# A vision-transformer tower: norms with an early square-root table, lag attention on VectorE alone, and its weights read back head by head

## The chip, the cores and the metric

One NeuronCore of a Trainium2 chip runs the whole network as one program. The metric is device time of one execution in microseconds (us). TensorE appears in the profile as PE (matmuls) and PEld (its weight loads), VectorE as DVE, ScalarE as ACT, GpSimd as POOL, and SyncE, which only starts transfers, as SP.

## The reference, cut to what matters

The input is 32 images; each becomes S = 65 positions of D = 256 channels. Four layers follow, each a normalised attention and a normalised feed-forward part. Three pieces of it matter here.

```python
def _layernorm(x, axis=-1, eps=1e-05):          # ahead of every part
    return (x - mean) / jnp.sqrt(var + eps)
# layer 1's attention normalises its already normalised input once more
xn = (x - mu) / jnp.sqrt(var + 1e-05) * ln_gamma + ln_beta
# layer 2's attention: 16 heads of 16 channels, 32 lags
strain = disp_win - disp[:, :, :, None, :]       # of each position against the 32 behind it
state  = (strain_for_state * cmask).sum(axis=3) / valid_counts
bond_act = gelu(strain @ w_strain + b_strain + state @ w_state_i + state_win @ w_state_j + rel_emb @ w_pos)
damage_act = gelu(strain @ w_damage + b_damage)
logits = bond_act @ w_bond_out - sigmoid(damage_act @ w_damage_out + b_damage_out) * 10.0
weights = jax.nn.softmax(jnp.where(cmask, logits, -jnp.inf), axis=-1)
out = jnp.einsum('bntd,bntde->bnte', weights, val_win) @ w_cproj + b_cproj
```

## The kernel before, in words

Activations lie with channels on the 128 partitions in two blocks (KC = 2) and the 32 x 65 = 2080 tokens in the free dimension. The parts run one after the other with a barrier of all engines between them; inside a part each engine has its own written-out list of instructions, and semaphores alone order the engines among each other. So the order of an engine's work is the order of its code.

**`layernorm`** (ten calls) works on NF = 5 tiles of 416 tokens. PE forms means (L103), DVE subtracts them (L175), ACT squares (L137), PE averages the squares, ACT takes the root (L143, whose table must be loaded first), DVE inverts (L183), PE spreads the result over the partitions into PSUM (L126), ACT copies it to SBUF (L150), POOL multiplies four tiles (L166) and DVE the last one (L185). With an affine part, ACT scales and shifts ten blocks after that (L158). Layer 1's attention is preceded by two such calls, the second of them on the first's output.

**`windows`** (lag attention) walks over NG = 8 groups of GS = 4 images. For each of 32 lags two sums are formed, one for the bond (L1814, a SCALAR_TENSOR_TENSOR on DVE) and one for the damage (TENSOR_TENSOR, L1766 on POOL for 26 lags, L1819 on DVE for six); ACT applies gelu to both at once (L1743); PE reduces four lags at a time to logits (a *quad*, L1634). Lags 0 to 15 of the order gather in PSUM banks 0 to 3 (half 0), the others in banks 4 to 7 (half 1). Twelve slots of `w_inner` hold sums that PE has not read yet. After a half, ACT takes a tanh of the damages (L1724) and DVE *combines* them with the bonds and the mask (L1778, L1782). PE turns the logits to positions (L1648), DVE *centres* them (row maximum and subtraction, L1789 and L1793), ACT takes the exponential (L1728), and the *normaliser* sums and inverts (L1800, L1802). SP writes the weights to a skewed array in DRAM. Between the lags of group g the inputs of group g+1 are *prepared*: displacement, turn, average, state, two strains and damage, each a step of PE and an eviction by ACT (`evict(x, 0)` to `evict(x, 6)`); the places of these in ACT's and DVE's lists are fixed by the lag number n.

**`windows_out`** is a loop of eight iterations of four images. Per image and per eight heads (a *unit*) PE transposes eight 65 x 65 blocks of weights (L1907), ACT copies them from PSUM (L1932), PE weighs the values with them (`head_outputs`, L1852), and DVE copies the result out (L1960). Values (L1895) stand at the start of an iteration, the projection (L1922) at its end; each iteration ends with a barrier. The weight matrix lies as position, position, head, so that one head's block is read with a stride of 16 numbers.

Of the kernel before, what the change touches and what calls it, by code (L numbers as in the profile page):

```python
# [24 lines left out]
KC = D // 128  # L25
# [45 lines left out]
def layernorm(nc, k, src, dst, affine=None, loads=None):  # L71

    sums, variance, spread = k.ps[0:2], k.ps[2:4], k.ps[4:6]
    Q = FT // 4
    k.norms += 1  # L80
    with ExitStack() as st:
# [6 lines left out]
        RB = sb("ln_rstd", [128, 2, FT])  # L88
        block = st.enter_context(nc.Block())
# [8 lines left out]
        def _(pe):  # L98
# [9 lines left out]
            for t in range(NF + 1):  # L108
# [11 lines left out]
                if t >= 1:  # L120
                    u = t - 1
                    pe.wait_ge(k.inverted, u + 1)
                    if u >= 2:
                        pe.wait_ge(k.copied, u - 1)
                    for b in range(4):
                        mm = nc.tensor.matmul(spread[u % 2][:, b * Q:(b + 1) * Q], k.PICK[:, b, :], RS[:, u % 2, :],  # L126
                                              start=True, stop=True)
                    mm.then_inc(k.spread, 1)

        @block.scalar  # L130
        def _(act):
            for t in range(NF + 2):
# [5 lines left out]
                if 1 <= t <= NF:  # L138
                    u = t - 1
                    act.wait_ge(k.varied, u + 1)  # L140
                    if u >= 2:
                        act.wait_ge(k.inverted, u - 1)
                    nc.scalar.activation(SD[:, u % 2], variance[u % 2][:, 0:Q], ACT.Sqrt,  # L143
                                         bias=k.EPS[:, 0:1]).then_inc(k.rooted, 1)
                if t >= 2:
# [4 lines left out]
                    nc.scalar.activation(RB[:, u % 2], spread[u % 2][:, 0:FT], ACT.Copy).then_inc(k.copied, 1)  # L150
            if affine:
                for t in range(NF):
                    if t < NF - 1:
                        act.wait_ge(k.normed, t + 1)
                    else:
                        act.wait_ge(k.multiplied, 1)
                    for c in range(KC):
                        nc.scalar.activation(dst[:, c, cols[t]], dst[:, c, cols[t]], ACT.Identity,  # L158
                                             scale=affine[:, c:c + 1],
                                             bias=affine[:, KC + c:KC + c + 1]).then_inc(k.shifted, 1)  # L160

        @block.gpsimd
        def _(pool):
            for t in range(NF - 1):
# [6 lines left out]
        def _(dve):  # L171
            for t in range(NF + 1):
# [11 lines left out]
            dve.wait_ge(k.copied, NF)  # L184
            nc.vector.tensor_tensor(dst[:, :, cols[NF - 1]], XC[:, NF - 1],  # L185
                                    RB[:, (NF - 1) % 2].unsqueeze(1).to_broadcast([128, KC, FT]),
                                    ALU.mult).then_inc(k.multiplied, 1)
# [3 lines left out]
def tokens(nc, k):  # L191

    with ExitStack() as st:
# [20 lines left out]
        def _(pool):  # L214
# [8 lines left out]
            nc.gpsimd.memset(k.EPS[:, 6:7], 0.25 - SMAGIC).then_inc(k.consts, 1)  # L223
            nc.gpsimd.memset(k.ZEROS[:, :], 0.0).then_inc(k.consts, 1)
# [27 lines left out]
        def _(dve):  # L252
            nc.vector.memset(k.PICK[:, :, :], 0.0).then_inc(k.copied, 1)
            dve.wait_ge(k.copied, 1)
            for b in range(4):
                nc.vector.memset(k.PICK[32 * b:32 * b + 1, b, :], 1.0).then_inc(k.copied, 1)
# [4 lines left out]

# [1259 lines left out]
def windows(nc, k, skewed):  # L1521
# [8 lines left out]
    ON_DVE = [4, 9, 14, 19, 24, 29]  # L1530
    NPOOL = LAGS - len(ON_DVE)
    PREP = 7
    with ExitStack() as st:
# [10 lines left out]
        WS = sb("w_weights", [S, GS, LAGS, HEADS])  # L1544
        MX = sb("w_max", [S, 2, HEADS])
        HB = sb("w_half_biases", [128, 2])
        P = k.A2W
# [16 lines left out]
        def pool_adds_before(n):  # L1564
            return n - sum(i < n for i in ON_DVE)

# [3 lines left out]
        def _(pe):  # L1570
            def disp(x):
                if x >= 2:
                    pe.wait_ge(k.combined, 2 * x - 2)
# [23 lines left out]
            def state(x):  # L1597
                pe.wait_ge(k.evicted, done(x, 2))
                if x >= 1:
                    pe.wait_ge(k.combined, 2 * x - 1)  # L1600
                for m in range(KC):
                    mm = nc.tensor.matmul(k.ps[m][:, 0:GT], P["state"], MD[:, m, :], start=True, stop=True)
                mm.then_inc(k.filled, 1)

            def strains(x):
                pe.wait_ge(k.evicted, done(x, 3))
                for to, w, wx in ((2, "strain", "wj"), (0, "nstrain", "wi")):
                    for m in range(KC):
                        nc.tensor.matmul(k.ps[to + m][:, 0:GT], P[w], DP[:, m, :], start=True, stop=False)
                        mm = nc.tensor.matmul(k.ps[to + m][:, 0:GT], P[wx], ST[:, m, :], start=False, stop=True)  # L1610
                    mm.then_inc(k.filled, 1)

            def damage(x):
                pe.wait_ge(k.evicted, done(x, 4))
                for m in range(KC):
                    mm = nc.tensor.matmul(k.ps[2 + m][:, 0:GT], P["wdam"], DP[:, m, :], start=True, stop=True)
                mm.then_inc(k.filled, 1)

            def zeros(half, first):

                for bank in range(4 * half, 4 * half + 4):
                    mm = nc.tensor.matmul(k.ps[bank][:, 0:GT], k.ZEROB[:, 0:128], k.ZEROB[:, 0:GT], start=first, stop=not first)
                return mm

            def quad(g, j):
# [11 lines left out]
                if i == 3:  # L1637
                    mm = zeros(half, False)
# [16 lines left out]
            strains(0)  # L1655
            damage(0)
            for g in range(NG):
                x = g + 1
                more = x < NG
                pe.wait_ge(k.evicted, done(g, 6))  # L1660
                zeros(0, True)
                quad(g, 0)
                if g:
                    to_positions(g - 1, 0)
                    to_positions(g - 1, 1)
                if more:
                    disp(x)
                quad(g, 1)
# [3 lines left out]
                if more:  # L1672
                    turn(x)
                quad(g, 2)
                if more:
                    average(x)
                quad(g, 3)
                if g:
                    pe.wait_ge(k.shifted, GS * g)
                    pe.wait_ge(k.combined, 2 * g)  # L1680
                if more:
                    pe.wait_ge(k.evicted, done(x, 2))
                zeros(1, True)
                quad(g, 4)
                if more:
                    state(x)
                quad(g, 5)
                if more:
                    strains(x)
                quad(g, 6)  # L1690
                if more:
                    damage(x)
                quad(g, 7)
# [4 lines left out]
        def _(act):  # L1698
            def evict(x, i):
# [8 lines left out]
                elif i == 3:  # L1708
                    done_ = nc.scalar.activation(ST[:, :, :], banks(0), ACT.Identity, bias=k.A2B[:, 2:3])
                elif i == 4:  # L1710
                    done_ = nc.scalar.activation(whole(ASs, x), banks(2), ACT.Copy)
                elif i == 5:
                    done_ = nc.scalar.activation(whole(BSs, x), banks(0), ACT.Identity, bias=k.A2B[:, 3:4])  # L1713
                else:
                    nc.scalar.activation(whole(ADs, x), banks(2), ACT.Copy)
                    done_ = nc.scalar.activation(whole(BDs, x), banks(2), ACT.Identity, scale=-1.0, bias=k.A2B[:, 4:5])  # L1716
                done_.then_inc(k.evicted, 1)

            def damages(g, half):

                act.wait_ge(k.bonded, QUADS * g + 4 * half + 4)
                if g or half:
                    act.wait_ge(k.multiplied, 2 * g + half)
# [8 lines left out]
            act.wait_ge(k.offset, 2)  # L1732
            for g in range(NG):
                x = g + 1
                after = {8: [0], 10: [1], 13: [2], 23: [3], 26: [4], 27: [5], 30: [6]} if x < NG else {}
                for n in range(LAGS):
                    inner = U[:, (LAGS * g + n) % SLOTS].rearrange("p a r s -> p (a r) s")[:, :, 0:S - LAG[n]]
                    act.wait_ge(k.added, LAGS * g + n + 1)
                    if n in ON_DVE:
                        act.wait_ge(k.gated, len(ON_DVE) * g + ON_DVE.index(n) + 1)  # L1740
                    else:
                        act.wait_ge(k.subtracted, NPOOL * g + pool_adds_before(n) + 1)
                    nc.scalar.activation(inner, inner, ACT.Gelu).then_inc(k.gelu0, 1)  # L1743
                    if n == 2 and g:
# [3 lines left out]
                    if n == 18:  # L1748
# [5 lines left out]

        @block.gpsimd
        def _(pool):
            for g in range(NG):
                pool.wait_ge(k.evicted, done(g, 6))
                for n, lag in enumerate(LAG):
                    if n in ON_DVE:  # L1760
                        continue
                    at = QUADS * g + n // 4
                    if at >= 3:
                        pool.wait_ge(k.bonded, at - 2)
                    w = S - lag
                    nc.gpsimd.tensor_tensor(U[:, (LAGS * g + n) % SLOTS, 1, :, 0:w], ADs[:, g % 2, :, 0:w], BDs[:, g % 2, :, lag:S],  # L1766
                                            ALU.add).then_inc(k.subtracted, 1)

        @block.vector
        def _(dve):  # L1770
            def combine(g, half):
# [6 lines left out]
                nc.vector.scalar_tensor_tensor(lg, SIG[:, :, :], -5.0, banks(4 * half), ALU.mult, ALU.add).then_inc(k.multiplied, 1)  # L1778
                dve.wait_ge(k.multiplied, i + 1)
                lg = lg.rearrange("p m (b s) -> p (m b) s", s=S)  # L1780
                mask = k.LMASK[:, half].unsqueeze(1).to_broadcast([128, R, S])
                nc.vector.scalar_tensor_tensor(lg, lg, HB[:, 1:2], mask, ALU.add, ALU.add).then_inc(k.combined, 1)  # L1782

            def centre(g, s):
# [8 lines left out]
                nc.vector.tensor_tensor(WS[:, s].rearrange("p j (m h) -> p m j h", m=KC), got,  # L1793
# [821 lines left out]
```

## Time and profile before

| | |
|---|---|
| three runs | 2990.62, 3003.61 and 3003.66 us, median 3003.61 us |
| profiled execution | 2995.11 us, of which the span is 2993.3 us |
| mean granted TensorE clock | 0.869 |
| busy: PE, DVE, ACT, POOL | 2361.6, 1603.4, 1253.8, 910.5 us |

The span is the time from the first to the last recorded instruction. A granted clock of 1.00 is 2.4 GHz, 0.50 is 1.2 GHz, and a mean in between says that a stretch had both. Since the parts don't overlap, a stretch of the trace belongs to one part, and a part's time is what can be gained or lost there.

### The profile page before, as it was taken

What the parts mean: (1) busy time and instruction counts of PE and PEld (TensorE: products, weight loads), DVE (VectorE), ACT (ScalarE), POOL (GpSimd) and SP (SyncE); (2) the same over time, 40 slices, a digit from 0 to 9 for tenths busy, and PEclk for the clock granted to TensorE, in tenths of its full rate; (3) what the DMA queues carried; (4) which work ended last, traced back from release to release, by engine and by line L of the source; (5) the groups of instructions that cost most, each with busy time, mean ns of one, the idle gap of its engine ahead of it and who ended that gap; (6) DMA issues with size and microseconds to landing.
All of it is one profiled execution on the core that took longest, in us unless ns stands there. A gap on an engine that the chain in (4) does not pass through costs nothing. (4 is left out here: it accounts for less than half of the span.)

```text
span 2993.3 us, 47324 instructions
## 1 busy us (share of the span) xinstructions
PE 2361.6 (79%) x18590; PEld 1761.0 (59%) x18590; DVE 1603.4 (54%) x2771; ACT 1253.8 (42%) x2216; POOL 910.5 (30%) x687
## 2 busy tenths in 40 slices
PE   7889898787899998399975676766884497899665
PEld 6777776443688886288863555544662143676443
DVE  1777776487456564111123888885336523699201
ACT  2676675343555553111112677772111012455222
POOL 1666774101100001400013768680001001687212
PEclk9999998899999998599986888886666698899687
DMA  5000000570000001345531000001110000000054
GB/s 186 1 1 1 2 1 1 156 175 1 1 2 1 2 2 44 124 164 181 171 114 36 1 15 8 15 15 37 43 43 0 4 1 0 1 2 2 20 171 148
DMA packets 59733, 141.96 MB, mean 47 GB/s; under 512 B 8986, under 2 KB 42044, under 8 KB 55692
## 3 DMA queue, kind: packets, MB, share of 16 engines
q1 hardware_dynamic: 54732, 126.41, 13.9%
q0 software_dynamic: 4800, 12.79, 1.3%
q8 instruction: 137, 2.24, 0.3%
q14 instruction: 64, 0.52, 0.1%
HBM read 96.57 MB, written 42.60 MB: 46 GB/s over the span
## 5 line engine op out<-in xcount | busy, mean ns | idle before, releaser
L166 POOL TENSOR_TENSOR normed_x<-ln_centred,ln_rstd 128x832 f32<-128x832 f32 x40 | 78.0, 1949 | 1216.2 <-ACT ln_rstd L150 1216.2
L1766 POOL TENSOR_TENSOR w_inner<-w_ad,w_bd 128x520 f32<-128x520 f32 (+12 forms) x208 | 272.4, 1345 | 124.5 <-ACT w_bd L1716 90.4
L1634 PE MATMUL banks<-w_inner,attn_logit_weights 128*32 128x220 f32 (+25 forms) x2048 | 147.9, 420 | 113.8 <-ACT w_inner L1743 113.6
L1743 ACT ACTIVATE w_inner<-w_inner 128x1040 f32<-128x1040 f32 (+31 forms) x256 | 210.7, 867 | 60.9 <-DVE w_inner L1814 23.3
L1814 DVE SCALAR_TENSOR_TENSOR w_inner<-w_as,pos_term,w_bs 128x520 f32<-128x520 f32 (+31 forms) x256 | 210.3, 871 | 24.8 <-ACT w_bs L1713 24.8
L287 PE MATMUL banks<-normed_x,weights_a 128*128 128x260 f32 x768 | 210.0, 400 | 7.9 <-PEq L188 7.9
L368 PE MATMUL banks<-normed_x,weights_a 128*128 128x260 f32 x768 | 196.4, 401 | 3.7 <-PEq L188 3.7
L1634 PEld LDWEIGHTS banks<-w_inner,attn_logit_weights 128*32 128x32 f32 x2048 | 104.4, 133 | 144.7 <-ACT w_inner L1743 133.0
L1459 DVE TENSOR_TENSOR tile_hidden<-tile_act,banks 128x256 f32<-128x256 f32 x96 | 40.5, 421 | 275.7 <-ACT tile_act L1337 275.7
L1491 POOL DMA_INDIRECT token_gathered<-expert_rows_out,route_rows_int x51 | 48.1, 944 | 415.9 <-DMA expert_rows_out<-tile_out 401.0
L1272 PE MATMUL banks<-tile_x,weights_b 128*128 128x256 f32 x600 | 146.7, 395 | 19.8 <-issue 19.8
L368 PEld LDWEIGHTS banks<-normed_x,weights_a 128*128 128x128 f32 x768 | 142.5, 195 | 26.8 <-issue 3.8
L287 PEld LDWEIGHTS banks<-normed_x,weights_a 128*128 128x128 f32 x768 | 133.9, 193 | 25.0 <-issue 8.0
L1272 PEld LDWEIGHTS banks<-tile_x,weights_b 128*128 128x128 f32 x600 | 116.2, 197 | 42.0 <-issue 26.1
L529 POOL TENSOR_SCALAR a_qk<-a_moved 128x520 f32<-128x520 f32 x64 | 128.0, 2001 | 40.6 <-DVE a_moved L579 37.5
L1337 ACT ACTIVATE tile_act<-banks 128x256 f32<-128x256 f32 x96 | 36.8, 383 | 228.3 <-PE banks L1272 228.3
L529 POOL TENSOR_SCALAR a_out<-a_out_moved 128x260 f32<-128x260 f32 x64 | 88.4, 1381 | 86.5 <-DVE a_out_moved L598 84.1
L2028 PE MATMUL banks<-normed_x,weights_a 128*128 128x416 f32 x160 | 64.5, 527 | 63.2 <-PEq L2014 63.2
L137 ACT ACTIVATE ln_squares<-ln_centred 128x832 f32<-128x832 f32 x50 | 44.8, 897 | 155.8 <-DVE ln_centred L175 155.8
L1932 ACT ACTIVATE wo_weights_t<-banks 65x520 f32<-65x520 f32 x64 | 38.4, 599 | 162.4 <-PE banks L1907 162.4
L2262 POOL TENSOR_TENSOR a_probs<-a_probs,a_sum 65x520 f32<-65x520 f32 x64 | 92.8, 1450 | 35.5 <-DVE a_sum L2292 35.5
L103 PE MATMUL banks<-residual,mean_weights 128*128 128x416 f32 x160 | 75.2, 609 | 31.1 <-PEq L2085 15.7
(337 smaller groups left out, 5632.7 us busy)
## 6 DMA issues: line engine op xcount, KB each, us to landing
weights_b<-in_experts SPq DMA_DIRECT2D x16, 1536.0 KB, 7.2
skewed_weights<-weights_b SPq DMA_DIRECT2D x8, 1576.2 KB
weights_third<-in_experts SPq DMA_DIRECT2D x8, 1536.0 KB, 7.1
tile_rows<-expert_rows_in SPq DMA_DIRECT2D x40, 256.0 KB, 7.1
expert_rows_out<-tile_out SPq DMA_DIRECT2D x40, 256.0 KB, 5.8
wo_weights<-skewed_weights SPq DMA_DIRECT2D x32, 264.1 KB
weights_b<-in_experts SPq DMA_DIRECT2D x11, 641.0 KB, 4.6
patches<-in_patches SPq DMA_DIRECT2D x8, 768.0 KB, 10.4
```

What stands on the lines that cost most here:

```text
L103: mm = nc.tensor.matmul(sums[t % 2][:, 0:FT], k.MEAN[:, :], src[:, c, cols[t]], start=(c == 0), stop=(c == KC - 1))
L166: nc.gpsimd.tensor_tensor(dst[:, :, cols[t]], XC[:, t], RB[:, t % 2].unsqueeze(1).to_broadcast([128, KC, FT]), ALU.mult).then_inc(k.normed, 1)
L287: mm = nc.tensor.matmul(bank[:, 0:GT], k.WQKV[:, c, at:at + 128], k.XN[:, c, g * GT:(g + 1) * GT], start=(c == 0), stop=(c == KC - 1))
L368: mm = nc.tensor.matmul(lin[n % 2][:, r, 0:GT], k.WQKV[:, c, at:at + 128], k.XN[:, c, g * GT:(g + 1) * GT], start=(c == 0), stop=(c == KC ...
L529: return nc.gpsimd.tensor_scalar(dst, ap, MAGIC - CLIP, -MAGIC, ALU.max, ALU.add)
L1272: mm = nc.tensor.matmul(bank[:, v * TILE:(v + 1) * TILE], w[:, o:o + 128], XG[:, j % 2, x, :], start=(x == 0), stop=(x == KC - 1))
L1634: mm = nc.tensor.matmul(cols(k.ps[4 * half + 2 * kind + m])[rows32, :, lag:S], k.LOGW[:, kind, 24 - at:56 - at], rows(U[:, slot, kind], m) ...
L1743: nc.scalar.activation(inner, inner, ACT.Gelu).then_inc(k.gelu0, 1)
L1766: nc.gpsimd.tensor_tensor(U[:, (LAGS * g + n) % SLOTS, 1, :, 0:w], ADs[:, g % 2, :, 0:w], BDs[:, g % 2, :, lag:S], ALU.add).then_inc(k.sub ...
L1814: nc.vector.scalar_tensor_tensor(U[:, slot, 0, :, 0:w], ASs[:, g % 2, :, 0:w], k.POS[:, lag:lag + 1], BSs[:, g % 2, :, lag:S], ALU.add, AL ...
L2028: nc.tensor.matmul(k.ps[n % 3][:, 0:FT], k.F2W1[:, c, m * 128:(m + 1) * 128], k.XN[:, c, cols[t]], start=(c == 0), stop=(c == KC - 1))
L2262: nc.gpsimd.tensor_tensor(by_head(SM[:, u % 4]), by_head(SM[:, u % 4]), SUM[:, u % 2].unsqueeze(2).to_broadcast([S, 8, S]), ALU.mult).then ...
```

## The change

**Norms.** A one-element square root (`ln_root`) opens ACT's list. The last two tiles, not the last one, are multiplied by DVE, which reads the spread result from PSUM; the copy of these two is gone. The spread is four matmuls over half the rows. The shifts of tiles 0 and 1 stand earlier in ACT's list. The two calls ahead of layer 1's attention become one, with scale 1 + eps and bias eps squared under the root.

**Lag attention.** DVE makes both sums of all 32 lags, POOL none. The preparation uses banks 6 and 7 for every step, in half 0 alone. Mask and bias are laid into PSUM by a matmul (`opened`), so that a combine is one instruction. The normaliser adds halves (five additions and a reciprocal). Places in the lists move: evictions after n = 6, 8, ..., 18, tanh of the half before after 3, exponential after 21, centring at 13, 14, 17 and 18, normaliser at 25. The weights lie as block, lag, head, and their transfers write runs half as long.

**Reading back.** The loop becomes one written-out sequence over 64 units. DVE's normalisation writes a second array by head (`wo_weights_by_head`), from which PE loads its blocks without stride. Copies of the output go from DVE to ACT; four weight loads are under way at a time.

```diff
@@ def layernorm(...)
-            for t in range(NF - 1):
+            for t in range(ON_POOL):
...
+            nc.scalar.activation(ROOT[:, :], k.EPS[:, 0:1], ACT.Sqrt)
...
+                dve.wait_ge(k.spread, t + 1)
+                nc.vector.tensor_tensor(halves(dst[:, :, cols[t]]), halves(XC[:, t]),
+                                        spread(t).unsqueeze(1).to_broadcast([128, KC, 2, 2 * Q]),
+                                        ALU.mult).then_inc(k.multiplied, 1)
@@ def windows(...)
+                if more:
+                    damage(x)
+                    pe.wait_ge(k.evicted, done(x, 6))
...
+                opened(1)
+                for j in range(4, QUADS):
+                    quad(g, j)
...
-                after = {8: [0], 10: [1], 13: [2], 23: [3], 26: [4], 27: [5], 30: [6]} if x < NG else {}
+                after = {6: [0], 8: [1], 10: [2], 12: [3], 14: [4], 16: [5], 18: [6]} if x < NG else {}
...
-                    if n == 15 and g:
+                    if n == 21 and g:
                         exponential(g - 1)
...
-                    if n in ON_DVE:
...
+                    if n == 0:
+                        dve.wait_ge(k.evicted, done(g, 6))
+                    nc.vector.tensor_tensor(U[:, slot, 1, :, 0:w], ADs[:, g % 2, :, 0:w], BDs[:, g % 2, :, lag:S],
+                                            ALU.add).then_inc(k.gated, 1)
...
-                        if n == 23:
+                        if n == 25:
                             normaliser(g - 1)
-                    if n == 20:
+                    if n == 27:
                         combine(g, 0)
@@ def windows_out(...)
+            def normalise(b):
+                wd = WD[:, b % RING].rearrange("p m (c h) -> p m h c", h=8)
...
+                for m in range(KC):
+                    done = nc.vector.tensor_tensor(WH[:, b % 2, m], wd[:, m], total[:, m].unsqueeze(2).to_broadcast([S, 8, S]), ALU.mult)
@@ the tower
-        layernorm(nc, k, k.H, k.XN)
-        layernorm(nc, k, k.XN, k.XN, k.A1LN)
+        layernorm(nc, k, k.H, k.XN, k.A1LN, twice=True)
```

On ACT, in the list of a middle group of `windows` before (`w_inner` are gelus of one lag, `w_weights` is the exponential, `w_tanh` the damages):

```order
L1743 ACTIVATE w_inner<-w_inner 128x16x50
L1728 ACT_TABLE_LOAD
L1728 ACTIVATE w_weights<-w_weights 65x2048
L1743 ACT_TABLE_LOAD
L1743 ACTIVATE w_inner<-w_inner 128x16x49
L1743 ACTIVATE w_inner<-w_inner 128x16x45
L1743 ACTIVATE w_inner<-w_inner 128x16x41
L1724 ACTIVATE w_tanh<-banks,w_half_biases 128x520
```

The same list now, from the gelu of width 49 on, the second one above:

```order
L1755 ACTIVATE w_inner<-w_inner 128x16x49
L1728 ACTIVATE w_bs<-banks,attn_biases 128x520
L1755 ACTIVATE w_inner<-w_inner 128x16x45
L1755 ACTIVATE w_inner<-w_inner 128x16x41
L1730 ACTIVATE w_ad<-banks 128x520
L1731 ACTIVATE w_bd<-banks,attn_biases 128x520
L1755 ACTIVATE w_inner<-w_inner 128x16x37
L1739 ACTIVATE w_tanh<-banks,w_half_biases 128x520
L1755 ACTIVATE w_inner<-w_inner 128x16x48
L1755 ACTIVATE w_inner<-w_inner 128x16x44
L1743 ACT_TABLE_LOAD
L1743 ACTIVATE w_weights<-w_weights 65x2048
```

The exponential stands behind the last eviction of the preparation and behind the tanh of half 0, no longer ahead of them.

On PE, at the end of an iteration of `windows_out` before (the weights' transposes are L1907, the weighing L1852, the projection L1922):

```order
L1895 MATMUL banks<-attn_val,wo_x 65x256 x8
L1907 MATMUL banks<-identity,wo_weights 65x65 x16
L1852 MATMUL banks<-wo_weights_t,wo_v 32x65 x8
L1907 MATMUL banks<-identity,wo_weights 65x65 x8
...
L1852 MATMUL banks<-wo_weights_t,wo_v 32x65 x16
L1922 MATMUL banks<-wo_out_t,attn_proj 128x260 x4
```

And in the middle of the written-out sequence now:

```order
L1908 MATMUL banks<-attn_val,normed_x 65x256 x2
L1919 MATMUL banks<-identity,wo_weights_by_head 65x65 x8
L1931 MATMUL banks<-wo_weights_t,wo_v 32x65 x8
L1919 MATMUL banks<-identity,wo_weights_by_head 65x65 x8
L1931 MATMUL banks<-wo_weights_t,wo_v 32x65 x8
L1940 MATMUL banks<-wo_out_t,attn_proj 128x260 x2
```

Values and half a projection stand between the units of single images, where before eight units in a row had neither.

## Rows read from the trace of the kernel before

**Rows 1.** The page's first line.

```profile
span 2993.3 us, 47324 instructions
```

**Rows 2.** Busy time of each engine by stretch: lag attention, reading back, layer 3's attention.

```profile
core 0: us, PE busy (x) PEld busy (x) DVE busy (x) ACT busy (x) POOL busy (x), PEclk, DMA share, GB/s
1887.00:1933.00 46.00, 34.08 (x339) 24.61 (x339) 38.59 (x48) 35.36 (x45) 34.51 (x26) 0.81 0.05 13
2052.70:2255.30 202.60, 174.11 (x1728) 129.72 (x1728) 75.54 (x184) 38.35 (x64) 1.80 (x1) 0.68 0.17 43
...
2741.00:2767.00 26.00, 22.30 (x291) 15.95 (x289) 24.25 (x50) 13.18 (x30) 19.30 (x15) 1.00 0.01 2
```

**Rows 3.** Timeline of the two norms ahead of layer 1's attention: start, length, instruction, [idle before].

```profile
721.48 0.30 PEld L103 LDWEIGHTS banks<-residual,mean_weights 128*128 128x128 f32 x2 [4.07 <-issue]
...
728.25 1.28 ACT L143 ACT_TABLE_LOAD   x1
...
742.05 1.97 DVE L185 TENSOR_TENSOR normed_x<-ln_centred,ln_rstd 128x832 f32<-128x832 f32 x1 [1.88 <-ACT ln_rstd L150]
...
763.88 6.34 ACT L158 ACTIVATE normed_x<-normed_x,attn_gamma_beta 128x416 f32<-128x416 f32 x10
...
771.30 3.97 PEld L287 LDWEIGHTS banks<-normed_x,weights_a 128*128 128x128 f32 x10 [8.04 <-issue]
```

**Rows 4.** Groups of instructions: busy us, mean ns of one, idle time before.

```profile
L175 DVE TENSOR_TENSOR ln_centred<-residual,banks 128x832 f32<-128x832 f32 x40 | 39.6, 991 | 85.6 <-PE banks L103 85.6
...
L1814 DVE SCALAR_TENSOR_TENSOR w_inner<-w_as,pos_term,w_bs 128x520 f32<-128x520 f32 (+31 forms) x256 | 210.3, 871 | 24.8 <-ACT w_bs L1713 24.8
...
L1743 ACT ACTIVATE w_inner<-w_inner 128x1040 f32<-128x1040 f32 (+31 forms) x256 | 210.7, 867 | 60.9 <-DVE w_inner L1814 23.3 <-DVE w_inner L1819 21.8 <-POOL w_inner L1766 15.1
...
L1800 DVE TENSOR_REDUCE attn_inverse_sums<-w_weights 65x64 f32<-65x2048 f32 x8 | 29.2, 3654 | 2.0 <-ACT w_weights L1728 2.0
```

**Rows 5.** Timeline of DVE in lag attention: the first sums, four late ones.

```profile
1653.47 5.23 DVE L1814 SCALAR_TENSOR_TENSOR w_inner<-w_as,pos_term,w_bs 128x520 f32<-128x520 f32 x5 [21.45 <-ACT w_bs L1713]
...
2027.58 0.51 DVE L1814 SCALAR_TENSOR_TENSOR w_inner<-w_as,pos_term,w_bs 128x376 f32<-128x376 f32 x1
2028.01 0.54 DVE L1819 TENSOR_TENSOR w_inner<-w_ad,w_bd 128x376 f32<-128x376 f32 x1
2028.47 2.44 DVE L1814 SCALAR_TENSOR_TENSOR w_inner<-w_as,pos_term,w_bs 128x344 f32<-128x344 f32 x5
...
2031.24 0.94 DVE L1814 SCALAR_TENSOR_TENSOR w_inner<-w_as,pos_term,w_bs 128x304 f32<-128x304 f32 x2
```

**Rows 6.** Timeline of POOL: the starts of groups 1 and 7.

```profile
1699.68 29.59 POOL L1766 TENSOR_TENSOR w_inner<-w_ad,w_bd 128x520 f32<-128x520 f32 x20 [9.23 <-ACT w_bd L1716]
...
1988.87 31.91 POOL L1766 TENSOR_TENSOR w_inner<-w_ad,w_bd 128x520 f32<-128x520 f32 x23 [9.92 <-ACT w_bd L1716]
```

**Rows 7.** Timeline of PE in one middle group: first quad, a later quad, the averages.

```profile
1947.85 3.53 PE L1634 MATMUL banks<-w_inner,attn_logit_weights 128*32 128x260 f32 x32 [4.08 <-ACT w_inner L1743]
...
1960.29 1.89 PE L1634 MATMUL banks<-w_inner,attn_logit_weights 128*32 128x252 f32 x32 [1.89 <-ACT w_inner L1743]
1962.11 2.00 PE L1593 MATMUL banks<-window_mean,w_disp_rows 65*128 65x65 f32 x16
```

**Rows 8.** Timeline of PE in the loop of `windows_out`: weighing, eight transposes, weighing.

```profile
2065.40 0.44 PE L1852 MATMUL banks<-wo_weights_t,wo_v 65*32 65x65 f32 x16
2065.76 1.11 PE L1907 MATMUL banks<-identity,wo_weights 65*65 65x65 f32 x8
2066.81 0.44 PE L1852 MATMUL banks<-wo_weights_t,wo_v 65*32 65x65 f32 x16
```

**Rows 9.** Timeline of PE in layer 3's attention, which transposes blocks without stride.

```profile
2639.80 1.14 PE L2161 MATMUL banks<-a_out_t,weights_a 128*128 128x260 f32 x4
2640.78 0.64 PE L2185 MATMUL banks<-identity,a_probs 65*65 65x65 f32 x8
2641.26 1.04 PE L2174 MATMUL banks<-a_keys,a_qk 128*65 128x260 f32 x4
```

More of the change, by code:

```diff
@@ L131, in _, with shift @@
         def _(act):
+            def shift(t):
+                if t < ON_POOL:
+                    act.wait_ge(k.normed, t + 1)
+                else:
+                    act.wait_ge(k.multiplied, t - ON_POOL + 1)
+                for c in range(KC):
+                    nc.scalar.activation(dst[:, c, cols[t]], dst[:, c, cols[t]], ACT.Identity, scale=affine[:, c:c + 1],
+                                         bias=affine[:, KC + c:KC + c + 1]).then_inc(k.shifted, 1)
+            nc.scalar.activation(ROOT[:, :], k.EPS[:, 0:1], ACT.Sqrt)
             for t in range(NF + 2):
@@ L149, in _ @@
                         act.wait_ge(k.normed, u - 1)
-                    nc.scalar.activation(RB[:, u % 2], spread[u % 2][:, 0:FT], ACT.Copy).then_inc(k.copied, 1)
+                    nc.scalar.activation(RB[:, u % 2].rearrange("p (a q) -> p a q", a=2), spread(u), ACT.Copy).then_inc(k.copied, 1)
+                if affine and t >= NF:
+                    shift(t - NF)
             if affine:
[L152 to L160, printed above, removed]
+                for t in range(2, NF):
+                    shift(t)
         @block.gpsimd
         def _(pool):
-            for t in range(NF - 1):
+            for t in range(ON_POOL):
                 pool.wait_ge(k.copied, t + 1)
@@ L1621, in zeros, with closed @@
+            def closed(half):
                 for bank in range(4 * half, 4 * half + 4):
-                    mm = nc.tensor.matmul(k.ps[bank][:, 0:GT], k.ZEROB[:, 0:128], k.ZEROB[:, 0:GT], start=first, stop=not first)
+                    mm = nc.tensor.matmul(k.ps[bank][:, 0:GT], k.ZEROB[:, 0:128], k.ZEROB[:, 0:GT], start=False, stop=True)
                 return mm
@@ L1666, in _ @@
                 if more:
-                    disp(x)
-                quad(g, 1)
+                    average(x)
+                    state(x)
+                quad(g, 2)
                 if g:
@@ L1672, in _ @@
                 if more:
-                    turn(x)
-                quad(g, 2)
+                    strain(x, 0)
+                    strain(x, 1)
+                quad(g, 3)
                 if more:
-                    average(x)
-                quad(g, 3)
+                    damage(x)
+                    pe.wait_ge(k.evicted, done(x, 6))
+                else:
+                    pe.wait_ge(k.evicted, done(g, 6))
                 if g:
                     pe.wait_ge(k.shifted, GS * g)
[L1680 to L1693, printed above, removed]
+                opened(1)
+                for j in range(4, QUADS):
+                    quad(g, j)
             for s in range(GS):
@@ L1777, in combine @@
                     dve.wait_ge(k.transposed, GS * g)
[L1778 to L1782, printed above, removed]
+                nc.vector.scalar_tensor_tensor(lg, SIG[:, :, :], -5.0, banks(4 * half), ALU.mult, ALU.add).then_inc(k.combined, 1)
             def centre(g, s):
@@ L1879, in _, with place, projection_of @@
+        def place(v):
+            return v // 2, v % 2
+        def projection_of(v):
+            g, r = (v - 11) // 8, (v - 11) % 8
+            return (g, r // 2) if 0 <= g < NG and r in (0, 2) else None
+        block = st.enter_context(nc.Block())
+        @block.gpsimd
+        def _(pool):
+            nc.gpsimd.memset(V32[:, :, :, :], 0.0).then_inc(k.padded, 1)
         @block.sync
         def _(sp):
[L1881 to L1884 removed]
@@ new lines, in weigh @@
+            def weigh(v):
+                b, c = place(v)
+                pe.wait_ge(k.copied, v + 1)
+                if c == 0:
+                    pe.wait_ge(k.values, b + 1)
+                if v >= 2:
+                    pe.wait_ge(k.out_moved, v - 1)
+                for h in (0, 2, 4, 6, 1, 3, 5, 7):
+                    r = 32 * (h // 2)
+                    mm = nc.tensor.matmul(PV[v % 2][r:r + 32, 0:S], V32[:, b % RING, 8 * c + h, :], PT[:, v % 2, h * S:(h + 1) * S],
+                                          start=(h % 2 == 0), stop=(h % 2 == 1))
+                mm.then_inc(k.weighted, 1)
```

315 lines of the change are left out of this document (160 added, 155 removed).

## The prediction

> **What bounds the kernel now.** The first line of the page gives the span [rows 1]: 2993.3 us of the profiled execution's 2995.11, so nearly all of the time can be read from the trace. That execution lies 8.5 us under the median of the runs shown, 3003.61. Since the parts run one after another, I read the table of busy time by stretch next [rows 2]. The reader should see two things there. In lag attention DVE, ACT, PE and POOL are each busy for 34 to 39 of 46 us: no engine is full, so the stretch is a ring of waits. In `windows_out` PE is busy for 174.11 of 202.60 us at a mean clock of 0.68, and nothing else is near: PE sets its time. Then the timelines. In the norms a table load lies between a square and the root that needs it, and one multiplication by DVE, then ten shifts, stand alone at the end [rows 3]. In lag attention POOL sits idle for 9 to 10 us at the start of each group [rows 6] while ACT evicts `w_bd`, the last prepared input; DVE's sums take 871 ns in the mean [rows 4] although one of 376 elements, taken in a pause of POOL, lasts 510 [rows 5].
>
> **Norms.** The two norms ahead of layer 1's attention take 771.30 - 721.48 = 49.8 us [rows 3]. One norm ends with DVE's product at 742.05 + 1.97 = 744.0, 22.5 after its start. The new one loses from that 1.28 of table load (its first square comes after the root's table is there, and ACT is idle ahead of it) and about 1.5 at the end: DVE's product from PSUM replaces the copy (0.5, by the overlap of copies and product) and is priced like L175, which reads one PSUM operand of the same size in 0.99 [rows 4], not 1.97. The ten shifts last 6.34; four now stand under POOL's and DVE's products, and what sticks out is about 3, with 1.1 for the barrier. That is 22.5 - 2.8 + 3 + 1.1 = 24, a saving of 25.8. Six plain norms save 1.28 + 1.5 = 2.8 each, 16.9; one whose root table is already there saves 1.5; the affine one in layer 2 saves 1.28 + 1.5 + 1.1 = 3.9. Sum 48; bounds 43 (the product stays at 1.97 in one of two tiles) and 52. The Trainium skill prices a switch differently: in "ScalarE: Activation LUTs", section "What ACT_TABLE_LOAD costs", each costs about 2.66 us with a drain behind the load. Here the root starts 1.29 after the load does, so no drain is seen; by the page's figure the eight loads would be worth 21.3 and not 10.3, and the kernel would be 11 us faster than the sum says, by an estimate from that page.
>
> **Lag attention, what the engines need.** A group has 8 x (65 x 32 - 496) = 12,672 elements of each of the two sums. DVE's starts are 0.43 apart behind a sum of 376 elements of one kind and 0.46 behind the other [rows 5], so all pairs take 12,672 / 376 x 0.89 = 30 us. Combines (2 x 0.70), four centrings (1.32 each) and the normaliser come on top. The normaliser was a reduction of 3.65 [rows 4] and a reciprocal; halving handles 1984 elements, at 0.43 / 376 each 2.2, and five waits and the reciprocal make 3.5. So DVE needs 40 per group, and without POOL it can't be shorter. ACT needs about 35.
>
> **The ring.** The order rows say what stands in it: the exponential now comes behind the last eviction and the tanh. Step by step through a middle group, from DVE's first sum: four pairs and a gelu, 5.3. PE then has four quads (1.89 each at high clock [rows 7]) and the whole preparation, which fills 21 with them: displacement, state, strains and damage are 32 passes at 0.98 for four [rows 9], the averages 2.0 [rows 7], turns and closing the rest. Evictions that PE waits for add 3.3 (eight of about 0.6, half of them behind gelus). At 29.5 the last input is evicted, and only now may PE open half 1. ACT goes on with three gelus and a tanh (2.7), the table load 1.28 [rows 3] and an exponential of 2048 elements, about 1.9 at the rate of the gelus [rows 4]: 35.4. DVE waits for it ahead of its normaliser (3.5) and has six pairs and a combine left (5.5): 44.5. One quad of a group, at least, ran at 3.53 and not 1.89 [rows 7], as the clock was low: 46.2. Now a group takes (1988.87 - 1699.68) / 6 = 48.2 [rows 6]. The first group has nothing of a group before in it and takes 34 (the ring up to the evictions, then four pairs and tanh), the last prepares nothing and is bounded by DVE and its tail, 41.3. 34 + 6 x 46.2 + 41.3 = 352.5, against 2031.24 + 0.94 - 1653.47 = 378.7 now [rows 5]. The start of the stage is 2 later (seven steps in one pair of banks), the tail 1.3 shorter. I take a gain of 25; bounds are 40 per group (DVE alone, gain 62) and 47.6 (two quads at low clock, gain 16). POOL's adds, now DVE's, cost nothing in this sum because the ring covers them: without that cover they would cost nothing below 40.
>
> **What a page makes of DVE.** Starts 0.43 apart under a length of 0.51 [rows 5] show one sum beginning before the last has ended. The Trainium skill speaks against that ("VectorE: DVE Perf Modes", section "The DRAIN you can't avoid"): the next instruction can't begin until the pipe is empty. It is a rival below, with the row's own lengths.
>
> **Reading back.** Now 2255.30 - 2052.70 = 202.6 for 32 images [rows 2], 6.33 each. Eight transposes with strided weights take 2066.81 - 2065.76 = 1.05, the weighing of a unit 2065.76 - 2065.40 = 0.36 [rows 8]. Eight without stride take 2641.26 - 2640.78 = 0.48, four passes of 260 columns 0.98 and, back to back, 0.22 each [rows 9]. Per image at high clock: two times 0.48 and 0.36 are 1.7, values (four passes) 0.9, projection (eight passes for four images) 0.44: 3.0. I add 0.4 for first loads after waits, 3.4. DVE per image has two products of 520 elements and the values' bias; with reads of stride 32 bytes priced by the row of the reduction, also a strided read (3654 / 2048 = 1.78 ns an element [rows 4]), that is 1.9 + 0.5 + 0.15 = 2.5: below 3.4, so the copy by head costs nothing, and would cost its excess over PE's period. ACT has two copies of 520 and two of 65, 1.7. A weight load has three images, 10 us, to land. Filling, draining and the barrier are about 11 once, in place of eight. 32 x 3.4 + 11 = 120, a gain of 82; bounds from 3.0 per image (94) to 5.4 at low clock (values 1.7, weighing 1.2, projection 0.9, transposes 1.6, so 18). High clock is chosen because the nearest stretch with such blocks, layer 3's attention, has 1.00 with PE busy 22.3 of 26 [rows 2]; the loop's 0.68 is for strided loads and waits at each barrier.
>
> **Sum.** 48 + 25 + 82 = 155; 2995.1 - 155 = 2840. A median may lie above a single execution as it does now; half of the 8.5 makes it 2844, said as **2845 us**.
>
> **Rivals.**
> - *The clock in `windows_out` stays where it is.* At 0.68 a period of 3.0 becomes 4.4, 32 x 4.4 + 11 = 152: 2845 + 32 = 2877. At 0.50 throughout, 5.4: 2909. For it speaks the row of the loop, against it the row of layer 3.
> - *The ring closes and DVE alone bounds lag attention*, 40 per group: 6 x 6.2 less, 2808. For it speaks that gelus and evictions overlap more than I let them; against it the exponential's place.
> - *Each sum of DVE holds the engine for its whole length*: pairs by 0.51 + 0.54 for 376 elements are 35.4, the ring's pieces on DVE grow by 18%: 2 per group and 6 at the ends, 2845 + 18 = 2863.
> - *The copy by head doesn't shorten the transposes.* At 1.05 they add 1.14 per image to 3.4, of which waits hide 0.4: + 22, 2867.
> - *The other side: slower.* Without POOL, PE at 1.2 GHz has its whole preparation ahead of half 1. With quads at 3.5 and passes doubled the ring's 21 become 40, and a group 46.2 + 16 = 62. Seven groups cost 7 x 16 = 112 more than forecast, and with 5.4 in `windows_out` 64 more: 2845 + 176 = 3021. It decides once a group exceeds about 60. The lag stretch has 0.81 now, which speaks against.
>
> **Chances.** Forecast 0.62, clock of reading back 0.15 near 2877 and 0.06 at 2909, DVE's bound 0.07, DVE's whole lengths 0.03, transposes 0.03, slower 0.03, same 0.01. The forecast alone reaches from 2815 to 2870; with the clock at 1.2 GHz in one part and DVE's bound in the other the range is 2800 to 2915. A difference under 0.5% can't be told from none here. Faster 0.96, same 0.01, slower 0.03.
>
> **What would show it.** Norms: eight table loads ahead of squares, last products near 1.0, one norm of 24 ahead of layer 1's attention. Lag attention: groups 46 apart, DVE's longest wait ahead of its normaliser, for the exponential. Reading back: 3.4 per image, eight transposes in 0.5, clock near 1. It is wrong if DVE's products by head pass 3 us an image, if groups take over 48, or if the clock falls with a PE that no longer pauses.

## The result, and the profile after

The changed kernel takes 2848.3 us in the median of four runs (2842.32 to 2852.43), the kernel before 2998.7 in the median of four beside it: a ratio of 0.9499, 95% interval 0.9467 to 0.9532. The forecast was 2845. The profiled execution takes 2842.32; the page's first line gives its span, against [rows 1]:

```profile
span 2840.5 us, 46717 instructions
```

A part is taken here from its first instruction to the first of the next part, the last one to the end of its last sum on DVE:

| part | before | after | gained | forecast |
|---|---|---|---|---|
| the two norms, now one | 49.8 | 24.8 | 25.0 | 25.8 |
| eight other norms | 189.3 | 164.0 | 25.3 | 22.3 |
| lag attention | 420.9 | 400.7 | 20.2 | 25 |
| reading back | 202.6 | 128.2 | 74.4 | 82 |
| layer 3's experts (not changed) | 180.6 | 170.6 | 10.0 | 0 |
| layer 0's attention (not changed) | 468.1 | 473.1 | -5.0 | 0 |

The four changed rows make 144.9 of the span's 152.8. So the total was near the forecast with two parts short by 5 and 8 us, the norms 2 over it, and 8 in parts whose code the change leaves alone.

**Norms.** The timeline of the joined norm, against [rows 3]:

```profile
719.13 1.28 ACT L150 ACT_TABLE_LOAD   x1 [14.99 <-PEq L776]
720.43 0.20 ACT L150 ACTIVATE ln_root<-small_constants 128x1 f32<-128x1 f32 x1
...
736.53 6.34 ACT L147 ACTIVATE normed_x<-normed_x,attn_gamma_beta 128x416 f32<-128x416 f32 x10
...
737.47 1.95 DVE L199 TENSOR_TENSOR normed_x<-ln_centred,banks 128x832 f32<-128x832 f32 x2
...
743.95 3.97 PEld L299 LDWEIGHTS banks<-normed_x,weights_a 128*128 128x128 f32 x10 [5.90 <-issue]
```

The load stands at the start, where ACT has nothing to do. Two products take the 1.95 that one took, and the shifts begin ahead of them, not behind.

**Lag attention.** DVE's timeline of a middle group, from its first sum to the next group's, against [rows 5]:

```profile
1843.37 0.75 DVE L1817 SCALAR_TENSOR_TENSOR w_inner<-w_as,pos_term,w_bs 128x520 f32<-128x520 f32 x1
...
1875.02 0.60 DVE L1817 SCALAR_TENSOR_TENSOR w_inner<-w_as,pos_term,w_bs 128x376 f32<-128x376 f32 x1
1875.54 0.54 DVE L1821 TENSOR_TENSOR w_inner<-w_ad,w_bd 128x376 f32<-128x376 f32 x1
1876.00 0.56 DVE L1817 SCALAR_TENSOR_TENSOR w_inner<-w_as,pos_term,w_bs 128x344 f32<-128x344 f32 x1
...
1880.87 1.22 DVE L1796 TENSOR_TENSOR w_half_sums<-w_weights 65x1024 f32<-65x1024 f32 x1 [3.88 <-ACT w_weights L1743]
...
1889.95 0.75 DVE L1817 SCALAR_TENSOR_TENSOR w_inner<-w_as,pos_term,w_bs 128x520 f32<-128x520 f32 x1
```

Six middle groups take 46.1 each (from the starts 1659.04 and 1935.40 of the first and last; forecast 46.2). DVE has one wait in a group, 3.88 ahead of the normaliser for the exponential: the place that the forecast named. The wait ends at 1880.87, 37.5 after the group's start (forecast 35.4, or 37.1 with its quad at low clock), and the next group starts 9.1 later (forecast 9.0). The groups of sums, against [rows 4]:

```profile
L1817 DVE SCALAR_TENSOR_TENSOR w_inner<-w_as,pos_term,w_bs 128x520 f32<-128x520 f32 (+31 forms) x256 | 158.2, 618 | 26.5 <-ACT w_bs L1728 22.4 <-PE banks L1637 3.3 <-PE banks L1649 0.8
...
L1821 DVE TENSOR_TENSOR w_inner<-w_ad,w_bd 128x520 f32<-128x520 f32 (+31 forms) x256 | 143.4, 560 | 2.6 <-ACT w_bd L1731 2.6
```

**Reading back.** Busy time by stretch: inside the part, its first 36 us, and all of it, against [rows 2]:

```profile
2040.00:2100.00 60.00, 60.00 (x996) 46.43 (x994) 50.16 (x83) 26.29 (x74) 0.00 (x0) 1.00 0.34 88
1996.34:2032.34 36.00, 34.30 (x294) 24.01 (x295) 17.94 (x29) 8.31 (x22) 1.79 (x1) 0.50 0.34 84
1996.34:2124.50 128.16, 123.34 (x1728) 92.00 (x1728) 87.88 (x144) 45.62 (x128) 1.79 (x1) 0.83 0.27 70
```

An image has 1728 / 32 = 54 matmul records. At clock 1.00 60 us hold 996 of them, 3.25 per image (forecast 3.4); at 0.50 36 us hold 294, 6.6 with the filling. PE's timeline of one image shows the transposes at 0.57 and 0.61 for eight, against 1.05 in [rows 8]:

```profile
2061.52 1.03 PE L1908 MATMUL banks<-attn_val,normed_x 128*65 128x256 f32 x4
2062.38 0.64 PE L1919 MATMUL banks<-identity,wo_weights_by_head 65*65 65x65 f32 x8
2062.95 0.43 PE L1931 MATMUL banks<-wo_weights_t,wo_v 65*32 65x65 f32 x16
2063.32 0.69 PE L1919 MATMUL banks<-identity,wo_weights_by_head 65*65 65x65 f32 x8
2063.93 0.27 PE L1931 MATMUL banks<-wo_weights_t,wo_v 65*32 65x65 f32 x4
```

DVE's copy by head takes 1.09 for 520 elements (64 instructions of 1088 ns), so DVE is busy 50.16 of 60 us: hidden, as forecast.

### The profile page after: what moved, and what is told of

Same layout as the page of the kernel before. It is cut to its first block and busy times, and to the rows that moved or that the text cites. A ratio compares the mean times of both kernels' runs of the same rounds, so it can differ in the third digit from the quotient of the medians.

```text
span 2840.5 us, 46717 instructions
## 1 busy us (share of the span) xinstructions
PE 2268.2 (80%) x18482; PEld 1686.5 (59%) x18482; DVE 1610.8 (57%) x2954; ACT 1245.9 (44%) x2256; POOL 611.1 (22%) x467
## 5 line engine op out<-in xcount | busy, mean ns | idle before, releaser
L179 POOL TENSOR_TENSOR normed_x<-ln_centred,ln_rstd 128x832 f32<-128x832 f32 x27 | 52.6, 1950 | 1112.3 <-ACT ln_rstd L168 1112.3
L1471 DVE TENSOR_TENSOR tile_hidden<-tile_act,banks 128x256 f32<-128x256 f32 x96 | 40.4, 421 | 275.1 <-ACT tile_act L1349 275.1
L1649 PE MATMUL banks<-w_inner,attn_logit_weights 128*32 128x260 f32 (+25 forms) x2048 | 133.8, 391 | 77.1 <-ACT w_inner L1755 77.1
L1817 DVE SCALAR_TENSOR_TENSOR w_inner<-w_as,pos_term,w_bs 128x520 f32<-128x520 f32 (+31 forms) x256 | 158.2, 618 | 26.5 <-ACT w_bs L1728 22.4
L1649 PEld LDWEIGHTS banks<-w_inner,attn_logit_weights 128*32 128x32 f32 x2048 | 95.9, 126 | 106.0 <-ACT w_inner L1755 94.7
L1821 DVE TENSOR_TENSOR w_inner<-w_ad,w_bd 128x520 f32<-128x520 f32 (+31 forms) x256 | 143.4, 560 | 2.6 <-ACT w_bd L1731 2.6
L541 POOL TENSOR_SCALAR a_qk<-a_moved 128x520 f32<-128x520 f32 x64 | 128.2, 2004 | 45.7 <-DVE a_moved L591 42.9
L110 PE MATMUL banks<-residual,mean_weights 128*128 128x416 f32 x160 | 77.3, 622 | 28.4 <-PEq L2127 13.4
L922 ACT ACTIVATE a_qk<-banks 128x260 f32<-128x260 f32 x128 | 49.5, 387 | 103.2 <-PE banks L299 103.2
L1268 PE MATMUL banks<-identity,tile_rows 128*128 128x128 f32 x160 | 25.8, 285 | 85.0 <-DMA tile_rows<-expert_rows_in 85.0
```

The lines of the kernel that those rows point to most:

```text
L110: mm = nc.tensor.matmul(sums[t % 2][:, 0:FT], k.MEAN[:, :], src[:, c, cols[t]], start=(c == 0), stop=(c == KC - 1))
L541: return nc.gpsimd.tensor_scalar(dst, ap, MAGIC - CLIP, -MAGIC, ALU.max, ALU.add)
L1649: mm = nc.tensor.matmul(cols(k.ps[4 * half + 2 * kind + m])[rows32, :, lag:S], k.LOGW[:, kind, 24 - at:56 - at], rows(U[:, slot, kind], m) ...
L1817: nc.vector.scalar_tensor_tensor(U[:, slot, 0, :, 0:w], ASs[:, g % 2, :, 0:w], k.POS[:, lag:lag + 1], BSs[:, g % 2, :, lag:S], ALU.add, AL ...
L1821: nc.vector.tensor_tensor(U[:, slot, 1, :, 0:w], ADs[:, g % 2, :, 0:w], BDs[:, g % 2, :, lag:S], ALU.add).then_inc(k.gated, 1)
```

## Experiments

Theory: the early root takes a table load off the chain; lag attention is a ring through the exponential that DVE's wait belongs to; reading back is bound by PE, whose transposes the copy by head halves. The rivals stand in the expectations.

**Two calls again** ahead of layer 1's attention, of the new norm.

```diff
-        layernorm(nc, k, k.H, k.XN, k.A1LN, twice=True)
+        layernorm(nc, k, k.H, k.XN)
+        layernorm(nc, k, k.XN, k.XN, k.A1LN)
```

> The new norm, but two calls ahead of layer 1's attention as before. If joining the two is worth what the forecast says, the pair takes a plain new norm (20 us to the next part, as the others) and an affine one (22 us): 42 in place of 24.8, so 17 us slower than the changed kernel. Rival: the joined norm has lost nothing but the ten shifts, and the pair takes under 32.

2865.2 us, ratio to before 0.9549 (0.9527 to 0.9572), 17 above the changed kernel. The pair takes 20.9 more than the joined norm. Joining is worth a whole norm.

**No early root.** The page meant is the Trainium skill's "ScalarE: Activation LUTs", section "What ACT_TABLE_LOAD costs".

```diff
-            nc.scalar.activation(ROOT[:, :], k.EPS[:, 0:1], ACT.Sqrt)
```

> The one-element square root at the start of each norm is left out, all else as changed. If only the load's own 1.28 us lay on the chain, as the trace of before says, each of eight norms gets 1.3 longer, 10 us in all. If a drain of about 1.4 comes with each load, as the skill's page has it, 2.7 each, 21 us in all. If the load is hidden anyway, nothing.

2854.9 us, ratio 0.9522 (0.9500 to 0.9543), too near the changed kernel's 0.9499 for the medians to tell. The profile tells: the nine norms are 11.7 us longer together: 0.4 in the joined one, 1.2 to 2.5 in the seven others that load the table, and 0.2 less in the one that loads none. ACT's timeline of one of them:

```profile
1145.65 0.90 ACT L155 ACTIVATE ln_squares<-ln_centred 128x832 f32<-128x832 f32 x1 [0.50 <-DVE ln_centred L187]
1146.57 1.28 ACT L161 ACT_TABLE_LOAD   x1
1147.86 0.35 ACT L161 ACTIVATE ln_std<-banks,small_constants 128x104 f32<-128x104 f32 x1
```

The root starts 1.29 after the load does. The page's drain of about 1.4 is not in this row, and the 11.7 lies near the 10.3 that the trace gave, far under the 21.3 worked out from the page.

**Transposes with a stride again.** DVE normalises in place; nothing is copied by head. The stride here is not quite the old one: the weights now lie in blocks of eight heads, so a head's block is read with a stride of 8 numbers, where the kernel before had 16.

```diff
-                    done = nc.vector.tensor_tensor(WH[:, b % 2, m], wd[:, m], total[:, m].unsqueeze(2).to_broadcast([S, 8, S]), ALU.mult)
+                    done = nc.vector.tensor_tensor(wd[:, m], wd[:, m], total[:, m].unsqueeze(1).to_broadcast([S, S, 8]), ALU.mult)
...
-                    mm = nc.tensor.transpose(Tr[v % 2][0:S, h // 4, (h % 4) * S:(h % 4 + 1) * S], WH[:, b % 2, c, h, :], k.IDENT[0:S, 0:S])
+                    mm = nc.tensor.transpose(Tr[v % 2][0:S, h // 4, (h % 4) * S:(h % 4 + 1) * S], wd[:, h, :], k.IDENT[0:S, 0:S])
```

> Reading back as changed, but DVE normalises in place and PE transposes the blocks with the old stride. If the copy by head is what shortens the transposes, eight take 1.05 again and an image 1.14 more at high clock: 36 us slower; up to 70 if the clock falls with it to the 0.68 of before. Rival: the written-out order without barriers has brought the gain, and the time changes by less than 10.

2891.3 us, ratio 0.9633 (0.9603 to 0.9662). Reading back takes 171.8, 43.6 more than changed. All of it, then PE's timeline at high clock, eight transposes in 1.00 and 1.12:

```profile
1999.00:2170.84 171.84, 167.54 (x1728) 128.91 (x1728) 62.22 (x144) 45.73 (x129) 1.79 (x1) 0.71 0.20 52
...
2062.68 1.07 PE L1920 MATMUL banks<-identity,wo_weights 65*65 65x65 f32 x8
2063.68 0.43 PE L1932 MATMUL banks<-wo_weights_t,wo_v 65*32 65x65 f32 x16
2064.05 1.20 PE L1920 MATMUL banks<-identity,wo_weights 65*65 65x65 f32 x8
2065.17 0.44 PE L1932 MATMUL banks<-wo_weights_t,wo_v 65*32 65x65 f32 x16
```

About 0.94 per image is 30 us; the rest goes with the mean clock, 0.71 against 0.83. So of the part's 74 us the copy by head brings 44 and the rest of the change there, above all the written-out sequence, the other 31. Of the 44, the 30 follow from the transposes; that the stride also costs clock is not shown, since this part's clock differs between kernels in which its code is the same, as the next runs show.

**POOL's adds back**, in the new order.

```diff
...
-                    act.wait_ge(k.gated, LAGS * g + n + 1)
+                    if n in ON_DVE:
+                        act.wait_ge(k.gated, len(ON_DVE) * g + ON_DVE.index(n) + 1)
+                    else:
+                        act.wait_ge(k.subtracted, NPOOL * g + pool_adds_before(n) + 1)
...
+                    nc.gpsimd.tensor_tensor(U[:, (LAGS * g + n) % SLOTS, 1, :, 0:w], ADs[:, g % 2, :, 0:w], BDs[:, g % 2, :, lag:S],
+                                            ALU.add).then_inc(k.subtracted, 1)
...
```

> The new order of lag attention, but 26 of 32 damage adds of a group are POOL's again. If moving the adds is what brought the gain, DVE's sums go back to 0.87 us in the mean and a group to 48 or more: 14 us slower or worse. Rival: the order and the single pair of banks did it, and a group stays at 46, within 4 us of the changed kernel.

2878.3 us, ratio 0.9603 (0.9579 to 0.9627). Of the six middle groups the first takes 47.4 and the others 51 to 52, not only more than 46.1 but more than the 48.2 of before, and lag attention 436.6 against 420.9: the new order without the move of the adds loses. DVE's sums for the bond are at 849 ns again:

```profile
L1839 DVE SCALAR_TENSOR_TENSOR w_inner<-w_as,pos_term,w_bs 128x520 f32<-128x520 f32 (+31 forms) x256 | 205.1, 849 | 31.0 <-ACT w_bs L1733 22.4 <-PE banks L1642 8.1 <-PE banks L1654 0.4
```

Reading back, whose code is the changed one, took 115.8 here: the first hint about its start.

**Normaliser behind the last lag.**

```diff
-                        if n == 25:
-                            normaliser(g - 1)
...
+                    if g and n == 31:
+                        normaliser(g - 1)
```

> The normaliser of the group before moves on DVE from lag 25 to behind the last lag, so that DVE no longer stands 3.9 us before it for the exponential with six lags behind it. If that wait is in the ring, as the forecast has it, a group falls from 46.1 to about 42.5 (DVE then waits for slots that PE frees) and the kernel gains 20 to 25 us. Rival: the ring runs through ACT's list and PE's preparation alone, DVE's wait is slack, and a group stays within 1 of 46.

2811.2 us, ratio 0.9377 (0.9354 to 0.9401). Groups take 42.6 to 43.4. Busy time by stretch, one middle group and reading back:

```profile
1834.56:1877.17 42.61, 31.17 (x356) 23.24 (x349) 42.30 (x82) 36.20 (x47) 0.00 (x0) 0.94 0.05 14
1978.45:2093.80 115.35, 110.73 (x1728) 83.48 (x1728) 87.86 (x144) 45.62 (x129) 1.80 (x1) 0.94 0.30 77
```

DVE is busy 42.30 of 42.61: the ring is open and DVE alone is the bound. Lag attention gains 21.6. Reading back again starts fast, 12.9 more.

**Four unused matmuls at the start of reading back.**

```diff
+            def warm(n):
+                for i in range(n):
+                    nc.tensor.matmul(proj[:, 0:GT], k.A2W["val"][:, 0, 0:128], k.XN[:, 0, 0:GT], start=True, stop=True)
...
                     values(v // 2 + 1)
+                    if v <= 0:
+                        warm(2)
```

> Reading back with four matmuls of 260 columns more at its start, whose result is not used, in the gaps in which PE waits for DVE's first values. The first 36 us of that part ran at 1.2 GHz in the changed kernel. If the gaps at the start are what keeps the clock down, the part takes 116 and not 128: 12 us faster. Rival: the first images have no projections among their matmuls, the clock stays low until these come, and the part stays at 127 to 130, or is longer by the 2 us of the extra matmuls.

2829.0 us, ratio 0.9429 (0.9401 to 0.9457). The part and its first 36 us:

```profile
1998.51:2113.28 114.77, 111.18 (x1736) 84.52 (x1737) 87.78 (x144) 45.61 (x129) 1.79 (x1) 0.96 0.30 78
1998.51:2034.51 36.00, 35.59 (x513) 26.74 (x514) 28.39 (x46) 13.92 (x38) 1.79 (x1) 0.93 0.42 107
```

513 records instead of 294 in the same 36 us: 13.4 gained for matmuls that take 1.74 and 0.88 us in two places, where PE had gaps. That they raise the clock at the start is shown; that the gaps were what kept it down is not, since the kernel with the late normaliser had them too and started fast.

**The new norms alone**, in the kernel before.

> The kernel before with the new norms alone. By the forecast it is 48 us faster, by the parts of the two traces 50. Rival: the norms' gain is shorter by what the earlier shifts and the products from PSUM take from other work, under 40. The last part, which the change doesn't touch, took 180.6 before and 170.6 after: if it is about 171 here, the 10 us were of that one execution; if 180, something in the other two parts of the change shortens it.

2941.4 us, ratio 0.9818 (0.9793 to 0.9844), 56 by the medians. The norms' own parts gain 50.4. Layer 3's experts take 171.9 here with nothing changed in front of them but norms. The norm right ahead of them is a new one as well, so this run can't tell a slow execution of before from an effect of the norms.

**Both edits together.**

> Both edits of the last two but one: the normaliser behind the last lag, and the matmuls at the start of reading back. If both theories hold, 32 to 37 us faster than the changed kernel (about 2815); if neither, the same.

2811.6 us, ratio 0.9384 (0.9360 to 0.9408), with reading back at 115.7. It equals the late normaliser alone, in which that part had a fast start already. The two are the best versions here, 37 us under the changed kernel.

**POOL beside DVE.** POOL's adds go from tiles that nobody writes to one that nobody reads.

```diff
...
+                    nc.gpsimd.tensor_tensor(spare[:, :, 0:w], left[:, :, 0:w], right[:, :, lag:S], ALU.add).then_inc(k.subtracted, 1)
```

> Lag attention as changed, DVE still makes all sums, but POOL makes its old 26 adds per group once more beside it, from other tiles into a spare one that nobody reads. Nobody waits for POOL. If POOL slows DVE's sums, they go from 0.62 and 0.56 us to 0.8 or more in the mean and a group of 46 to over 50. Rival: with POOL's share back, groups of 51 came from waiting for POOL's results, and here a group stays at 46.

2985.2 us in the median, ratio 0.9904 (0.9862 to 0.9947). Middle groups take 57 to 62. The groups of DVE's sums:

```profile
L1836 DVE SCALAR_TENSOR_TENSOR w_inner<-w_as,pos_term,w_bs 128x520 f32<-128x520 f32 (+31 forms) x256 | 209.8, 819 | 23.1 <-ACT w_bs L1728 22.4 <-PE banks L1637 0.7
L1840 DVE TENSOR_TENSOR w_inner<-w_ad,w_bd 128x520 f32<-128x520 f32 (+31 forms) x256 | 197.3, 771 | 2.6 <-ACT w_bd L1731 2.6
```

0.2 us more for each sum, with no wait for POOL: it is POOL's running beside DVE that lengthens them. The eight runs spread from 2949 to 3013. The profile is of the slowest, and in it reading back takes 181.1; below, all of that part and 90 us inside it:

```profile
2112.16:2293.23 181.07, 176.00 (x1728) 128.14 (x1728) 87.62 (x144) 45.72 (x129) 1.79 (x1) 0.56 0.19 49
2142.00:2232.00 90.00, 90.00 (x813) 65.90 (x812) 41.18 (x68) 21.38 (x60) 0.00 (x0) 0.50 0.18 46
```

By these records PE has no pause in the 90 us, and yet stays at 1.2 GHz.

**The changed kernel again.**

> The changed kernel itself, for a second profile. Reading back took 128 us with its first 36 us at 1.2 GHz in the changed kernel, and 115 in two kernels with the same code for this part. If the low start belongs to one execution, it may be 115 here; if it hangs on where the part lies in the program's sequence, 128 again.

2843.3 us in one run; reading back takes 128.1, and its first 36 us are at 0.50 again. Layer 3's experts take 170.9.

**POOL beside, and the four matmuls.**

> The kernel with POOL's idle adds, in whose profile reading back ran at a mean clock of 0.56 and took 181 us, with the four unused matmuls at the start of that part. If these matmuls bring the clock up wherever the part begins, it takes 115 here too and the runs lie within 10 us of each other; if the two kernels with them were in luck, its time varies as without them, by some 60 us.

2946.0 us in the median of four (2944.5 to 2952.5), ratio 0.9808 (0.9777 to 0.9838). Lag attention takes 515 as without the matmuls, DVE's sums 813 and 775 ns, reading back 114.8:

```profile
2113.13:2227.93 114.80, 111.07 (x1736) 84.16 (x1737) 87.78 (x144) 45.63 (x129) 1.79 (x1) 0.96 0.31 78
```

The four runs lie within 8 us where the eight without the matmuls spread over 64, which points at this part for that spread.

## Why the prediction was right, and where its steps were off

**The total** (2845; 2848.3) came nearer than its terms: in the two traces, lag attention and reading back are 12.4 us short of the forecast, and 2.2 more in the norms and 7.9 in parts that the change leaves alone, for which the sum has no term, make up for most of it. That share of the agreement is luck.

**Norms** (48; 50.3 measured): right in its steps, with one norm, the one ahead of lag attention, gaining 5.0 and not 2.8. The early root, the joining and the products from PSUM were each seen, the first two by taking them away.

**Lag attention** (25; 20.2): the middle groups' ring was right to 0.1 us, so were its pieces ahead of and behind the exponential (37.5 and 9.1), and the late normaliser shows that the wait for it was on the ring. What was mis-sized is the two ends: the first group took 40.4 and not 34, the last 43.4 and not 41.3. For the last, in which DVE waits 0.6 in all, it is the price of DVE's sums. The rows chosen for it stand behind a reciprocal, and a sum there is short (0.51); any other of 376 elements in the changed kernel takes 0.60, as 1875.02 shows, and the next start is 0.52 away and not 0.43. So DVE needs 42.3 per group and not 40, and the rival in which DVE bounds the groups at 40 could not have come. In the first group, from 1618.60 on, the last input is evicted at 34.0 and not 29.5, of which 2.62 is DVE's wait for `w_bd` behind its first sum. Then DVE's last four pairs start another 3.0 later, behind a quad of half 1, for which the 34 has no term. No run took these waits away:

```profile
1621.98 0.70 DVE L1821 TENSOR_TENSOR w_inner<-w_ad,w_bd 128x520 f32<-128x520 f32 x1 [2.62 <-ACT w_bd L1731]
...
1651.91 0.69 ACT L1731 ACTIVATE w_bd<-banks,attn_biases 128x520 f32<-128x520 f32 x1
...
1655.57 0.60 DVE L1817 SCALAR_TENSOR_TENSOR w_inner<-w_as,pos_term,w_bs 128x368 f32<-128x368 f32 x1 [0.81 <-PE banks L1649]
```

**Reading back** (82; 74.4): the mechanism was right and the period near (3.25 against 3.4: eight transposes take 0.57 to 0.61 and not 0.48, but the 0.4 for waits isn't there, as PE is busy 60.00 of 60 us). The step that failed is the clock, "High clock is chosen", for the first 36 us. There a sign came that the prediction had named for being wrong: a low clock with PE hardly pausing (34.30 of 36 us at 0.50). This is the rival of the clock in small: not all of the part, as there, but its start. With the four matmuls the part takes 115, 5 less than the forecast's 120.

**DVE holding on for whole lengths** (Trainium skill, "VectorE: DVE Perf Modes", section "The DRAIN you can't avoid"): starts 0.52 apart under a length of 0.60 at 1875.02 say no here. The prediction named one half of that section: its next lines say that an op which isn't held starts earlier, and the row agrees with these. **The other side**, PE bounding at 1.2 GHz, did not come: a group's clock was 0.85.

**What was not foreseen**: 10 us in layer 3's experts. With the same code they took 180.6 in the one execution of before that is profiled and 170.3 to 177.3 in the twelve of the other kernels: it varies without a change of its code, and that execution had the longest. Since all twelve have the new norms, a share of theirs is not excluded, and the cause stays open. Layer 0's attention, 5 longer after, took 468.1 before and 466.9 to 476.2 in the twelve.

## What to carry over

A wait of an engine in the middle of its list can be in a ring although no engine is full; move the waiting work to where its input is surely there, and see which engine then has no idle time left. Look at the clock of the first tens of microseconds of a part that PE bounds; where it is low, try a few more matmuls in PE's gaps there. Take an instruction's price from rows with the same neighbours as it will have.

## What the runs showed of the hardware

POOL's adds lengthen DVE's sums though the two share no data: 618 to 819 ns and 560 to 771 in the mean. Eight transposes of 65 x 65 blocks take 1.05 us when they are read with a stride of 16 numbers (the kernel before) and 1.00 to 1.12 with 8, without stride 0.57 to 0.61. And one code for reading back took 115 to 181 us, by its clock: 0.94 in two kernels, 0.83 in four profiles, 0.56 in one, where PE was busy without a pause for 90 us at 0.50. Three kernels with four more matmuls at its start had 0.94 to 0.96, and 114.8 to 115.7. What decides the clock without them was not found.
